# Two-layer graph network: scatters from a ring of four, chunk sums on VectorE, a Newton step on ScalarE

**Trace summary.** One profiled execution on the slowest core, in us unless ns is written; L12 is line 12 of the kernel. 1 busy time (PEld: TensorE's weight loads), 2 busy tenths in 40 slices (PEclk: granted clock), 3 DMA queues, 4 the chain that ended last, 5 costly groups with the idle time before them and its releaser, 6 DMA issues.

```text
span 610.6 us, 8166 instructions
## 1 busy us (share of the span) xinstructions
PE 477.2 (78%) x2265; PEld 269.1 (44%) x2265; DVE 455.5 (75%) x1241; ACT 233.9 (38%) x500; POOL 369.6 (61%) x326
## 2 busy tenths in 40 slices
PE   5759675557698648878897898846999999999971
PEld 1646343445576524434444344312454445444430
DVE  8756786658698556778767877568999999999840
ACT  0624443456365534344334434231333343334210
POOL 1687777777762266555878877657567656553210
PEclk9979859689889759999999999987999999999997
DMA  5899988568653366696776657644444344322000
GB/s 129 298 315 327 326 299 290 167 120 221 170 158 126 133 171 218 231 283 234 226 240 234 231 178 276 209 152 141 127 131 144 113 137 125 123 90 90 30 30 11
DMA packets 43948, 110.76 MB, mean 181 GB/s; under 512 B 10808, under 2 KB 11764, under 8 KB 43370
## 3 DMA queue, kind: packets, MB, share of 16 engines
q1 hardware_dynamic: 26622, 68.60, 34.0%
q0 software_dynamic: 17280, 41.63, 22.5%
HBM read 63.81 MB, written 52.02 MB: 190 GB/s over the span
## 4 chain that ended last, share of the span: by engine, by line
PE 35%; DVE 19%; DMA 11%; issue 10%; ACT 6%; POOL 5%; POOLq 0%; DVEq 0%; SPq 0%; ACTq 0%
PE bank L999 12%; PE bank L1078 8%; DMA psort_scratch<-Pt,rank_s 6%; PE bank L1018 3%; PE bank L1093 3%; ACT hs_o L785 3%; DVE st L1409 2%; DVE xg L1416 2%; DMA Pt<-psort_scratch 2%; PE bank L1010 2%; POOL skey_scratch L517 2%; DVE near L1339 1%; DVE Pt L1282 1%; ACT hs_o L805 1%; PE bank L969 1%
## 5 line engine op out<-in xcount | busy, mean ns | idle before, releaser
L999 PE MATMUL bank<-WT,hT 128*128 128x512 f16 x480 | 110.3, 380 | 9.4 <-issue 6.6
L1078 PE MATMUL bank<-WA,hs_o 128*128 128x512 f32 x160 | 74.0, 605 | 2.9 <-ACT hs_o L805 1.2
L999 PEld LDWEIGHTS bank<-WT,hT 128*128 128x128 f16 x480 | 45.8, 98 | 60.6 <-issue 9.8
L999 PE MATMUL bank<-WT,M 128*128 128x512 f16 x240 | 60.1, 404 | 1.9 <-DVE M L1364 1.5
L373 POOL TENSOR_TENSOR base<-base,bo_rot 128x1024 f32<-128x1024 f32 (+1 forms) x22 | 50.0, 2276 | 9.4 <-DMA base<-x_dram 9.1
L512 POOL DMA_INDIRECT XO<-x_dram,sx_i x20 | 22.3, 1116 | 38.9 <-DVE XO L1395 29.5
L1078 PEld LDWEIGHTS bank<-WA,hs_o 128*128 128x128 f32 x160 | 28.7, 189 | 33.4 <-issue 28.7
L969 PE MATMUL bank<-WA,M 128*128 128x128 f32 x120 | 21.1, 321 | 28.4 <-DVE Pt L1282 28.2
L517 POOL DMA_INDIRECT out_dram<-WA,drow_i x20 | 20.2, 1008 | 31.4 <-DVE WA L1512 27.1
L999 PEld LDWEIGHTS bank<-WT,M 128*128 128x128 f16 x240 | 24.8, 109 | 29.8 <-issue 7.4
L1282 DVE SCALAR_TENSOR_TENSOR Pt<-bank,ur,Dr 128x128 f32<-128x128 f32 x60 | 18.0, 382 | 24.9 <-DMA psort_scratch<-Pt,rank_s 19.5
(11 more groups left out here) (264 smaller groups left out, 1302.1 us busy)
## 6 DMA issues: line engine op xcount, KB each, us to landing
base<-x_dram SPq DMA_DIRECT2D x26, 512.0 KB, 5.2
out_dram<-base SPq DMA_DIRECT2D x26, 512.0 KB, 3.9
hs_o<-x_dram SPq DMA_DIRECT2D x13, 512.0 KB, 5.6
out_dram<-hs_o SPq DMA_DIRECT2D x13, 512.0 KB, 4.9
Pt<-psort_scratch SPq DMA_DIRECT2D x20, 256.0 KB, 3.2
x1c_scratch<-XO SPq DMA_DIRECT2D x20, 256.0 KB
kv_scratch<-xg SPq DMA_DIRECT2D x20, 256.0 KB, 3.5
kv_scratch<-vw_f SPq DMA_DIRECT2D x20, 256.0 KB, 3.1
```

Of the source, the lines that this page charges most:

```text
L999: last = eng.matmul(bank[:, :], h_parts[:, a, k * C:(k + 1) * C], w_parts[w][:, c, k, :], start=(k == 0 and i == 0), stop=(k == 3 and i == 2))
L1078: last = eng.matmul(banks[7][:, :], oT[q][:, k * C:(k + 1) * C], wo_sb[:, k, :], start=(k == 0), stop=(k == 3))
```

**Starting point.**

| | before |
|---|---|
| median of 3 runs | 614.87 us |
| profiled execution | 612.35 us, span 610.6 us |
| busy: TensorE, VectorE, ScalarE, GpSimd | 477.2, 455.5, 233.9, 369.6 us |
| stage A, 82 to 206 us | GpSimd busy 66.5 of the first 86 us |
| stage B, 206 to 398 us | TensorE busy 152.59, VectorE 134.35, GpSimd 130.09 of 192 us |
| stage C, 424 to 477 us | TensorE busy 52.42 of 53 us, VectorE 49.72, ScalarE 19.58; granted clock 0.96 |
| stage C, 512 to 547 us | TensorE busy 34.57 of 35 us, VectorE 32.89; granted clock 1.00 |
| one 128x1024 chunk's addition | 2.36 us on GpSimd (stage B), 1.13 us on VectorE (stage A) |

**Task.**

```python
h = jnp.maximum(_layernorm(x), 0.0)
# layer 0: filter W from edge features, messages from h[dst], summed by src
W = (shifted_softplus(f_ij @ Wf1 + bf1) @ Wf2 + bf2) * rcut_ij[:, None]
agg = segment_sum(messages(xs[idx_j], xv[idx_j], u, W), idx_i)
x = x + concat([shifted_softplus(agg_s @ W1_s) @ W2_s, (agg_v @ W1_v) @ W2_v])
h = jnp.maximum(_layernorm(x), 0.0)
# layer 1: attention over the edges that end in a node (8 heads)
q = h @ Wq.T + bq; k, v = split(h @ Wkv.T + bkv)
a = einsum('ehc,ehc->eh', q[tgt], k[src]) * scale
attn = softmax of a over the edges with the same tgt
x = x + segment_sum(attn * v[src], tgt) @ Wo.T + bo
```

**Patch.** It does five things. The message rows are written to four buffers in turn (`Pt` and two tiles of `XO`) where there were two. The scatters of the two kinds of keys take 9 and 11 steps of stage A where they took 8 and 8; what hangs on them moves by a step or more, the destination columns behind the loop. The additions of stage B's 13 chunks move from GpSimd to VectorE, between two of its operations. In stage B a small matmul stands behind two of the four key groups of matmuls and not behind three, and a table load of ScalarE stands ahead of the work at the end of stage A. In stage C the Newton step that refines the inverse deviation (5 VectorE operations per tile) becomes 7 ScalarE activations, 5 of them in a chain, and the gather of `x1c` runs two tiles ahead and not one.

```diff
--- before.py
+++ after.py
@@ -25,6 +25,7 @@
 NOROW = 30000
 OFF = 20000
 IR = 6
+PR = 4
 PEEL = 4
 PEEL_A = 6
 CH = 1024
@@ -232,6 +233,8 @@
         st, mv = pair("st", [P, 12]), pair("mv", [P, 4])
         std, rstd, nb = pair("std", [P, 2]), pair("rstd", [P, 2]), pair("nb", [P, 2])
         near = pair("near", [P, 2])
+        step = pair("step", [P, 3])
+        three_halves = sb("three_halves", [P, 1])
         h = pair("h", [P, D])
         hd = pair("hd", [P, C])
         hT = pair("hT", [P, 5 * C])
@@ -336,7 +339,8 @@
         av_mom, as_std, av_nb, as_h, av_hd, ap_T, as_hT, ap_X, av_M, ap_O, as_D, as_S, av_P = (
             sem(n) for n in ("av_mom", "as_std", "av_nb", "as_h", "av_hd", "ap_T",
                              "as_hT", "ap_X", "av_M", "ap_O", "as_D", "as_S", "av_P"))
-        a_scat = sems("a_scat")
+        a_scat = [sem(f"a_scat{r}") for r in range(PR)]
+        rows_out = [Pt[0][:, :], Pt[1][:, :], XO[:, 10, :], XO[:, 11, :]]
         g_skey = sem("g_skey")
 
         d_sk, bv_sk = sem("d_sk"), sem("bv_sk")
@@ -356,7 +360,7 @@
         p_norm, s_norm, v_scale, s_w = (sem(n) for n in ("p_norm", "s_norm", "v_scale", "s_w"))
         d_dk, cg_src = sem("d_dk"), sem("cg_src")
         c_x, c_xd, c_kv, c_out = (sems(n) for n in ("c_x", "c_xd", "c_kv", "c_out"))
-        (cv_mom, cs_rstd, cv_nb, cs_hd, cp_Td, cs_hTd, cv_hTd,
+        (cv_mom, cs_rstd, cs_nb, cs_hd, cp_Td, cs_hTd, cv_hTd,
          cp_q, cv_q, cv_ks, cv_a, cp_aT, cs_aT, cv_fwd, cv_e, cp_E, cs_ex, cv_mask,
          cs_carry, cv_vw, cp_cum, cv_den, cv_o, cp_oT, cs_oT, cp_y, cv_y, cg_y) = (
             sem("c_" + n) for n in (
@@ -447,17 +451,17 @@
                     eng.wait_ge(by_dst.v_rank, NT // Q + 1)
                     dst, src = ((wq_sb, wq), (wk_sb, wk), (wv_sb, wv))[tau // 2 - 1]
                     eng.dma_start(dst, src).then_inc(d_wl1, 16)
-                if tau == 11:
+                if tau == 12:
                     eng.wait_ge(g_skey, 16 * NT)
                     eng.wait_ge(p_filt, 4 * EP // D)
                     sorted_tiles(skey, 1, src_tiles, d_sk)
-                if tau == 17:
+                if tau == 21:
                     for k in range(2):
                         eng.wait_ge(a_drec[k], 8 * NT)
                     sorted_tiles(drec, 2, XO[0:NT, 4, P + 1:3 * (P + 1)], d_dk)
             over_tiles(eng, 2, step_a, PEEL_A + 6)
-            for b in range(2):
-                eng.wait_ge(a_scat[b], 8 * NT)
+            for r in range(PR):
+                eng.wait_ge(a_scat[r], 16 * NT // PR)
 
             def step_b(tau, b):
                 q = 1 - b
@@ -469,7 +473,7 @@
                     base_load(FIRST + IN_A + k)
                 k = chunk_of_b(tau)
                 if k is not None:
-                    base_store(FIRST + IN_A + k, g_base, FIRST + k + 1)
+                    base_store(FIRST + IN_A + k, v_base, IN_A + k + 1)
                 if tau == 6:
 
                     eng.wait_ge(d_wl1, 48)
@@ -502,6 +506,7 @@
             eng.memset(zero_row[:, :], 0.0).then_inc(g_const, 1)
             eng.memset(none_i[:, :].bitcast(f32), float(NONE)).then_inc(g_const, 1)
             eng.memset(eps[:, :], EPS).then_inc(g_const, 1)
+            eng.memset(three_halves[:, :], 1.5)
             eng.memset(half[:, :], 0.5).then_inc(g_const, 1)
             eng.memset(norow_i, NOROW).then_inc(g_const, 1)
             eng.iota(slot_i[:, :], [[P, NT]], base=0, channel_multiplier=1).then_inc(g_const, 1)
@@ -563,10 +568,10 @@
                     t = tau - 5
                     wait(eng, av_P, t + 1)
                     wait(eng, as_S, t + 1)
-                    scatter(psort, pick("pa", t, 1 - b, rank_s, [a_scat]), Pt[1 - b][:, :], ROWS, a_scat[1 - b])
-                for t in spread(tau, 8):
+                    scatter(psort, rank_s[:, t:t + 1], rows_out[t % PR], ROWS, a_scat[t % PR])
+                for t in spread(tau, 9):
                     scatter(skey, rank_s[:, t:t + 1], key_f[:, t:t + 1].bitcast(i32), ROWS, g_skey)
-                for t in spread(tau - 8, 8):
+                for t in spread(tau - 9, 11):
                     scatter(drec, rank_d[:, t:t + 1], edge_f[:, t].bitcast(i32), ROWS, a_drec[t % 2])
             over_tiles(eng, 5, step_a, PEEL_A + 4)
             eng.wait_ge(as_h, NT)
@@ -582,9 +587,6 @@
                 if real(tau + AHEAD):
                     wait(eng, bv_x1, tau - 1)
                     rows_to_slot(tau + AHEAD)
-                k = chunk_of_b(tau)
-                if k is not None:
-                    add_bias(eng, FIRST + IN_A + k, g_base)
                 for t in spread(tau, NT // 2):
                     scatter(table, srow_i[:, t:t + 1], slot_i[:, t:t + 1], N, g_table)
                 if tau == NT // 2:
@@ -620,14 +622,15 @@
                 eng.wait_ge(b_x1c[q], 8 * NT)
             for t in range(2):
                 x1_rows(t)
+            x_rows(2)
+            x1_rows(2)
 
             def step_c(tau, b):
-                if real(tau + 1) and tau > 0:
-                    x1_rows(tau + 1)
+                if real(tau + 2) and tau > 0:
+                    x1_rows(tau + 2)
                 if real(tau):
                     t = tau
                     if t == 0:
-                        x_rows(2)
                         for q in range(2):
                             eng.wait_ge(b_k[q], 8 * NT)
                             eng.wait_ge(b_v[q], 8 * NT)
@@ -716,8 +719,8 @@
                     wait(eng, s_norm, i)
                     eng.activation(squares, w.rearrange("p k d -> p (k d)"), ACT.Square,
                                    accum_out=norm2[:, i:i + 1]).then_inc(s_norm, 1)
-                if 15 <= tau < 20:
-                    key_group(sk_f, tau - 15, 2)
+                if 16 <= tau < 21:
+                    key_group(sk_f, tau - 16, 2)
                 if tau == 13:
                     eng.wait_ge(p_norm, 1)
                     eng.activation(norm[:, :], banks[7][:, 0:3], ACT.Sqrt).then_inc(s_norm, 1)
@@ -740,10 +743,11 @@
                     wait(eng, av_P, t - 1)
                     eng.activation(Dr[q][:, :], banks[4][:, 0:3 * C], ACT.Copy,
                                    scale=rcut[:, bass.ds(t, 1)]).then_inc(as_D, 1)
-                    wait(eng, a_scat[q], dma_count(t - 2, q))
-                    eng.activation(Pt[q][:, 0:C], banks[4][:, 3 * C:4 * C], ACT.Copy,
+                    wait(eng, a_scat[t % PR], 16 * (t // PR))
+                    eng.activation(rows_out[t % PR][:, 0:C], banks[4][:, 3 * C:4 * C], ACT.Copy,
                                    scale=rcut[:, bass.ds(t, 1)]).then_inc(as_S, 1)
             over_tiles(eng, 3, step_a, PEEL_A)
+            eng.preload_act_table_set(EXP_AND_LN)
             weight_high(1, wk_sb)
             for g in range(2):
                 key_group(dk_f, g, 8)
@@ -752,7 +756,6 @@
                 key_group(dk_f, g, 8)
             for c in range(FIRST + IN_A - BR, FIRST + IN_A):
                 eng.wait_ge(base_out[chunk_buffer(c)], 16 * chunk_use(c))
-            eng.preload_act_table_set(EXP_AND_LN)
             def step_b(tau, b):
                 q = 1 - b
                 if real(tau - 2):
@@ -813,10 +816,23 @@
                 if real(tau + 1):
                     t = tau + 1
                     wait(eng, cv_mom, 2 * (t + 1))
+                    eng.activation(step[q][:, 0:1], mv[q][:, 1:2], ACT.Identity, bias=eps[:, :])
+                    eng.activation(step[q][:, 1:2], mv[q][:, 0:1], ACT.Copy, scale=-1.0)
                     eng.activation(std[q][:, 0:1], mv[q][:, 1:2], ACT.Ln, bias=eps[:, :]).then_inc(cs_rstd, 1)
-                    wait(eng, cs_rstd, 2 * t + 1)
+                    wait(eng, cs_rstd, 6 * t + 1)
                     eng.activation(rstd[q][:, 0:1], std[q][:, 0:1], ACT.Exp, scale=-0.5).then_inc(cs_rstd, 1)
-                    wait(eng, cv_nb, 5 * (t + 1))
+                    wait(eng, cs_rstd, 6 * t + 2)
+                    eng.activation(near[q][:, 0:1], rstd[q][:, 0:1], ACT.Square).then_inc(cs_rstd, 1)
+                    wait(eng, cs_rstd, 6 * t + 3)
+                    eng.activation(near[q][:, 0:1], near[q][:, 0:1], ACT.Copy, scale=step[q][:, 0:1]).then_inc(cs_rstd, 1)
+                    wait(eng, cs_rstd, 6 * t + 4)
+                    eng.activation(near[q][:, 0:1], near[q][:, 0:1], ACT.Identity, bias=three_halves[:, :], scale=-0.5)\
+                       .then_inc(cs_rstd, 1)
+                    wait(eng, cs_rstd, 6 * t + 5)
+                    eng.activation(rstd[q][:, 0:1], near[q][:, 0:1], ACT.Copy, scale=rstd[q][:, 0:1]).then_inc(cs_rstd, 1)
+                    wait(eng, cs_rstd, 6 * t + 6)
+                    eng.activation(nb[q][:, 0:1], rstd[q][:, 0:1], ACT.Copy, scale=step[q][:, 1:2]).then_inc(cs_nb, 1)
+                    wait(eng, cs_nb, t + 1)
                     wait(eng, cp_Td, t - 1)
                     eng.activation(h[q][:, :], xd[t % XR], ACT.Relu, bias=nb[q][:, 0:1],
```

(31 more changed lines are left out.)

**Forecast.** Limits: scatter landings and GpSimd's issue rate in the first stage, a VectorE and TensorE loop in the second, TensorE in the attention. Terms 6 + 1.3 + 5 + 0.5, about 13 us off 614.9, gave 602 us, range 593 to 611.

**Effect.** The edit saved 3.8% of the run time.

| | before | after |
|---|---|---|
| median | 613.96 us (4 runs, 610.49 to 616.27) | 591.6 us (4 runs, 589.54 to 593.81) |
| ratio | | 0.9617, 95% interval 0.9581 to 0.9653 |
| profiled execution | 612.35 us, span 610.6 us | 593.81 us, span 591.8 us |

What follows compares the result with a forecast made beforehand.

Steps and rivals of the forecast that it cites:

- the ring of four buffers: Edge messages: removes both writers' waits for landed scatters, not the full 47 us; 6 us gained, with the key spread.
- That bound: Edge messages: GpSimd's issue of some 80 indirect transfers, 106 us after about 80, keeps the stage from ending before 190.
- The spread of the key scatters: Edge messages: twenty steps for the keys spread GpSimd's load more evenly; part of the 6 us expected there.
- The table load: End of the edge messages: putting ScalarE's table load earlier gains 1.3 us.
- Stage B: Sums by source node with keys and values, looping through VectorE and TensorE: 5 us gained together.
- operations of VectorE no longer stretched: Stage B: tiny operations stretched by GpSimd's additions in 12 of 20 steps, about 0.65 us each; 8 us gained.
- the additions on VectorE: Stage B: 1.13 us each, ahead of an operation that waits for ScalarE; 0.2 to 0.3 us each stays, 3 us.
- an earlier small matmul: Stage B: shortens a wait of 1 us per tile, but key matmuls then end last; 1 or 2 us.
- The Newton step: Attention: relieving VectorE of it is worth nothing, as TensorE is busy 98 to 99% at nearly full clock.
- The gather two tiles ahead: Start of the attention: gathering a tile earlier gains about 1 us; the sum has 0.5.

**Why the prediction was right in its direction and short in its size.**

The forecast was 602 us, range 593 to 611, faster. The time is 591.6 us, 22.4 us off where 13 were summed. In the traced pair, 18.8 us apart, the stages gained: the edge messages 12.6 us (6 foreseen), the passage to the sums by source node 3.0 (1.3), those sums 1.9 (5), the start of the attention 4.0 (about 1, counted as 0.5), the rest of it -2.7 (nothing).

**Main cause, right in kind, its term too small.** The change's largest part is the ring of four buffers: rows of finished messages no longer wait until an older scatter has landed. With the ring alone the kernel went from 614.43 to 603.69 us, and the waits of ScalarE and VectorE for a landed scatter from 47.1 to 21.8 us. The prediction said that these waits overlap and that GpSimd, with some 80 indirect transfers at 1.35 us, can't end the stage before 190 us (its own terms, 80 and 106, give 186). That bound was near the mark: in the five kernels with the ring and the spread the last row scatter is issued at 188.9 to 190.7 us, in the changed kernel 12.6 us earlier than before. The failed step is the 6 us taken for the whole stage, half of what the bound left, on no row of its own. Once the writers don't wait, GpSimd's pauses for a finished row shrink too (19.6 to 4.9 us), and the stage comes down to the bound.

**The spread of the key scatters.** It was to even out GpSimd's load. Alone it gives nothing (614.38 against 614.43 us): with two buffers the wait for landing sets the pace and not the number of transfers per step. Beside the ring the last scatter was at 189.4 us and not 192.6; that pair of kernels also differs by the table load, which lies behind that mark.

**The table load, 1.3 us foreseen.** From the last scatter to the first normalised tile of stage B the time fell from 18.8 to 15.9 us, with the parts of stage A together. Besides the load of 1.29 us a tiny operation there had lasted 2.85 us. Ring, spread and table load together took the kernel from 612.53 to 598.18 us, about two thirds of the gain.

**Stage B, 5 us foreseen.** They were summed from 8 us for operations of VectorE no longer stretched, 3 us lost to the additions on VectorE, and 1 or 2 us for an earlier small matmul, which is 6 or 7 and not 5. The first two have their mechanism: with the additions back on GpSimd the first Newton operation took 683 ns on average and not 149, and stage B 168.2 us against 162.6 to 164.4 in the three kernels that add on VectorE. VectorE hid 9.3 of 14.7 us of additions in a wait for ScalarE. The small matmul brought nothing that a trace shows: with the additions on GpSimd in both, stage B takes 168.2 us with it early and 167.4 us without. And with the additions back the kernel's time didn't change (590.42 against 591.6 us, with intervals that leave room for a few us). The failed step is the addition of a gain within one stage to the whole, as if the next stage would keep it: behind stage B the changed kernel lost 3.7 us again, 3.1 of them in two stretches in which its clock was the lower one.

**The Newton step, "worth nothing".** This step failed. TensorE's busy share of 98 to 99% was read as "TensorE alone sets the pace". With the Newton step back on VectorE the changed kernel took 596.16 us, 4.6 us more. Two things were overlooked. In the kernel before TensorE waited in front of the sums' weight load for VectorE's mask, 9.9 us in 17 steps of stage C. In the chain of waits there the pair of sum matmuls takes 1.05 us,

```profile
521.19 1.05 PE bank L1093 x2
```

and 0.86 us with the step on ScalarE and the gather as before: that is the whole difference between a step of 8.71 and one of 8.52 us. From the second to the nineteenth tile's sum the move is worth 2.7 us by itself (148.9 to 146.2 us). And the change itself loads VectorE in that stage, by what follows, so that beside the earlier gather the move is worth 5.4 us or more there (157.1 us without it, 149.4 and 151.7 in two kernels with it).

**The gather two tiles ahead, "about 1 us" gained at the start.** The sign was wrong. With the gather of `x1c` back to one tile ahead, all else changed, the kernel took 584.59 us (ratio to the kernel before 0.9531, interval 0.9491 to 0.9572, against 0.9617, 0.9581 to 0.9653). The earlier gather moves GpSimd's addition of 1.28 us in time, onto VectorE's first scan, whose median goes from 0.47 to 1.06 us. In the changed kernel's steady part the steps without such a meeting take 8.52 us and the eleven with it 8.62 to 9.72 us; from the second to the nineteenth tile's sum that is 151.7 us against 146.2. Here the gain had been looked for in the wait, and nobody asked what the new order on GpSimd would run beside.

The Trainium skill states the mechanism, in "SBUF — State Buffer", section "SBUF: two separate sides": the port pair that VectorE and GpSimd share is an exclusive lock for a whole instruction, which the one that starts first gets, and a VectorE operation with two SBUF inputs contends for it with a GpSimd operation that reads SBUF. This case's trace agrees: the scan, with two inputs in SBUF, began 0.33 us after the addition it met and ended 0.29 us after that one's end; in stage B of the kernel before nine of the first Newton operations began within an addition, and each ended 0.03 us after it. The moments of a tile's rows, which have one input, took 694 or 695 ns each in that stage, whether they ran within an addition (8 of 20) or not:

```profile
L1409 DVE BATCH_NORM_STATS2 st<-XO 128x6 f32<-128x512 f32 x20 | 13.9, 694 | 0.7
```

**What stays open.** The first sum of stage C comes 29.4 us after stage B's last normalised tile, and before 33.4 us. With the Newton step back it is 31.0 us, with the gather back 29.3 us, with the additions back 29.5 us, and in the three kernels built from the kernel before 34.7 to 36.5 us. So neither the gather nor the additions have a part in it. The Newton step may have 1.6 us, which is less than kernels with the same code differ by there; the split of the key matmuls (two groups and two, not three and one) was not tried alone and may have the rest. TensorE's clock differs too, at a stretch ahead of the first sum: the second tile's 12 query matmuls took 4.34 us in the changed kernel at a granted clock of 0.62, between the levels of 1.2 and 2.4 GHz, and 2.75 us with the gather back at 1.00, the level of 2.4 GHz, after TensorE had stood idle for 1.9 and 2.8 us ahead of them. The price of the gather's earlier issue is 5 us by the ratios and 7 us by the medians, which were taken beside different runs of the kernel before (613.96 and 612.53 us). With the additions back on GpSimd everything from the first sum on took 3.7 us less, with the same code: 1.7 us between the first two sums, at a granted clock of 1.00 and not 0.83, and 1.4 us behind the last sum, where the changed kernel's clock was 0.87 and 0.78 and the other's 1.00. What set the clock apart is not known.

**What to carry to other kernels.**

Where a buffer is waited for until a transfer has landed and landing takes up to 10 us against a step of 5, more buffers come first; evening out the queue is worth nothing until then. If the bound of the next engine has been worked out, take the gain down to that bound as the likely case unless a row shows what stops short of it. When the order on GpSimd changes, look up in the timeline which two-input VectorE operations its elementwise work will run beside, and treat a TensorE that is 99% busy as sharing the pace with any engine for which its weight loads still wait. Where two parts of a change load or relieve the same engine, try each with the other taken back: here the Newton step's move was worth 2.7 us or 5 to 8 us by where the gather stood.

**What the runs showed of the hardware.**

- A VectorE operation on 128x1 elements with two inputs in SBUF took 149 ns on average in the changed kernel's stage B and, with GpSimd's additions there, 683 ns; the scan of 8x127 took 469 ns undisturbed and up to 2,210 ns.
- The scatters of the message rows took a median of 4.3 us to land before and 7.2 us in the changed kernel (longest 9.2 and 10.6): landing got slower while the kernel got faster, since with four buffers the writers wait for it only 23.1 us and not 47.1.
- The chain from the logarithm to the shift, seven dependent ScalarE activations on 128x1 elements, took 2.06 us in the changed kernel; with its last five steps on VectorE it took mostly 1.5 us before. The longer chain did not hold up TensorE in the steady part: TensorE waited for `h` once, for 3.0 us at the start, since `h` is made a step ahead.
